# Routed rows placed in halves of 64: 44 whole and 8 mixed tiles in place of 55

**Profiler page.** How to read it: one execution, slowest core, us unless ns; L and a number is a source line. 1 busy time by engine, 2 the same in 40 slices (tenths; PEclk the granted TensorE clock), 3 DMA queues, 4 the chain that set the end, 5 groups by cost and what they waited for, 6 DMA issues and landing times.

```text
span 812.3 us, 18233 instructions
## 1 busy us (share of the span) xinstructions
PE 737.1 (91%) x6299; PEld 457.5 (56%) x6300; DVE 492.1 (61%) x946; ACT 313.7 (39%) x611; POOL 348.4 (43%) x375
## 2 busy tenths in 40 slices
PE   0098898989999999999999979999999999999995
PEld 0088886754564646555454545656565666666552
DVE  7999478869675748568754425554444444444443
ACT  6977344362351524353333313332323232323231
POOL 2279663111640213100377634555545454555433
PEclk9999999999999999999999989999999999999998
DMA  7266481240821253965515286978968767686754
GB/s 289 59 180 125 86 294 36 79 116 1 211 62 58 72 141 99 234 148 162 144 52 165 53 209 141 178 128 141 141 135 124 147 121 147 129 137 130 126 94 60
DMA packets 124795, 104.67 MB, mean 129 GB/s; under 512 B 92896, under 2 KB 93024, under 8 KB 124096
## 3 DMA queue, kind: packets, MB, share of 16 engines
q1 hardware_dynamic: 96960, 46.26, 25.1%
q0 software_dynamic: 15248, 33.73, 22.1%
q10 hardware_dynamic: 12528, 23.86, 10.5%
HBM read 48.46 MB, written 28.15 MB: 94 GB/s over the span
## 4 chain that ended last, share of the span: by engine, by line
PE 76%; DVE 11%; DMA 5%; issue 4%; ACT 2%; POOL 1%; POOLq 0%; ACTq 0%; DVEq 0%
PE PS L2334 11%; PE PS L2335 11%; PE PS L2336 11%; PE PS L1264 9%; PE PS L1266 9%; PE PS L1265 9%; PE PS L726 6%; DMA out_dram<-work 2%; PE PS L2357 2%; PE PS L885 1%; PE PS L1481 1%; PE PS L1419 1%; DVE work L927 1%; DVE big L1629 1%; DVE work L1634 1%
## 5 line engine op out<-in xcount | busy, mean ns | idle before, releaser
L2334 PE MATMUL PS<-big,work 128*128 x493 | 166.1, 337 | 5.7 <-DMA work<-big 3.8
L2335 PE MATMUL PS<-big,work 128*128 x493 | 166.1, 337 | 0.0
L2336 PE MATMUL PS<-big,work 128*128 x493 | 166.0, 337 | 0.0
L2506 POOL DMA_INDIRECT out_dram<-work x55 | 87.3, 1588 | 113.5 <-DMA out_dram<-work 71.9
L2399 ACT ACTIVATE work<-PS 128x768 f16<-128x768 f16 x55 | 44.6, 811 | 164.1 <-PE PS L2357 161.0
L2448 DVE SCALAR_TENSOR_TENSOR work<-work 128x352 f16<-128x352 f32 x55 | 32.2, 585 | 88.6 <-ACT work L2406 88.6
L1884 POOL DMA_INDIRECT slots_dram<-work x48 | 48.9, 1020 | 79.8 <-DVE work L2250 61.4
L2490 POOL DMA_INDIRECT big<-x_dram,work x55 | 56.4, 1026 | 45.9 <-POOL work L2487 44.8
L2334 PEld LDWEIGHTS PS<-big,work 128*128 128x128 f16 x493 | 48.5, 98 | 40.9 <-issue 7.3
L2336 PEld LDWEIGHTS PS<-big,work 128*128 128x128 f16 x493 | 48.5, 98 | 36.3
L2335 PEld LDWEIGHTS PS<-big,work 128*128 128x128 f16 x493 | 48.4, 98 | 33.6
(11 more groups left out here) (296 smaller groups left out, 1617.4 us busy)
## 6 DMA issues: line engine op xcount, KB each, us to landing
big<-in_weights ACTq DMA_DIRECT2D x33, 272.0 KB, 3.3
work<-in_weights ACTq DMA_DIRECT2D x31, 272.0 KB, 3.1
x_dram<-big SPq DMA_DIRECT2D x24, 256.0 KB, 3.1
out_dram<-big SPq DMA_DIRECT2D x24, 256.0 KB, 2.9
work<-in_shared ACTq DMA_DIRECT2D x20, 256.0 KB, 4.5
work<-big POOLq DMA_DIRECT2D x5, 512.0 KB, 5.7
big<-big SPq DMA_DIRECT2D x4, 384.0 KB, 4.7
big<-in_shared SPq DMA_DIRECT2D x1, 1280.0 KB, 13.1
```

Of the source, the lines that this page charges most:

```text
L2334: pe.matmul(out, x_high, w_high, start=start, stop=False)
L2335: pe.matmul(out, x_high, w_low, start=False, stop=False)
L2336: return pe.matmul(out, x_low, w_high, start=False, stop=stop)
L2506: pool.indirect_dma_start(out_d, bass.IndirectOffsetOnAxis(ap=S_NUM[u][:, 0:1], axis=0), YO[u], None, compute_op=ALU.add).then_inc(s_add[u ...
```

**Old kernel.**

- time, median of 3: 811.88 us (811.82 to 811.89)
- the profiled execution: span 812.3 us, 0.4 us above the median
- TensorE busy: 737.1 us, 91% of the span
- VectorE, ScalarE, GpSimd busy: 492.1, 313.7, 348.4 us
- the chain that ended last: PE 76%, DVE 11%, DMA 5%, issue 4%
- first and last matmul of the routed tiles: starts at 474.6 and 804.6 us
- TensorE idle before the routed products: 5.7 us, of which 3.8 for the DMA that turns the rows
- granted clock, 480 to 780 us: 1.00

**Reference program.**

```python
h = hidden_states.reshape(-1, H)                       # 3072 x 512
scores = jax.nn.softmax(h @ gate_weight.T, axis=-1)    # 8 experts
topk_w, topk_i = _group_limited_topk(scores)           # 2 experts for each row
wmat = (one_hot(topk_i, N_EXPERTS) * topk_w[..., None]).sum(axis=1)
g = jnp.einsum('th,nfh->ntf', h, gate_w)               # F = 352
u = jnp.einsum('th,nfh->ntf', h, up_w)
e = jnp.einsum('ntf,nhf->nth', jax.nn.silu(g) * u, down_w)
routed = jnp.einsum('nth,tn->th', e, wmat)
shared = jax.nn.silu(h @ sh_gate_w.T) * (h @ sh_up_w.T) @ sh_down_w.T
return routed + shared                                 # and the residual h
```

**Patch.** The list is sorted in halves of 64. An expert with n halves gets whole tiles, one half in a mixed tile of its own (tile 12 + e, second half) and, where n leaves one over, an extra half that is put into the first half of some mixed tile. Slots are first counted in a list without the mixed tiles and then moved to where they lie.

```diff
-SLOT_TILES = (2 * ROWS + E * (P - 1)) // P          # 55
+PART = P // 2
+MIXED_TILES = E
+MIXED0 = 12
+MIXED1 = MIXED0 + MIXED_TILES
+WHOLE_TILES = whole_tiles()                         # 44
+SLOT_TILES = WHOLE_TILES + MIXED_TILES
+SLOT_WORDS = 4
```

A slot has four words in place of two (the row for a first choice, the row, the weight, the row for a second choice). On VectorE the counts have 22 steps in place of 9, the slots 12 in place of 7, the table 23 in place of 9 (part of it shown), and the offsets 15 in place of 10:

```diff
         def route_table():
+            v.tensor_scalar(SLT, SL, 1.0 / PART, 1.0 / (2 * PART) - 0.5 - A_ROWS / PART, ALU.mult, ALU.add).then_inc(did("fl"), 1)
+            v.tensor_scalar(SH0, SL, float(P * MIXED0), float(P * MIXED_TILES), ALU.is_ge, ALU.mult).then_inc(did("sa"), 1)
+            v.tensor_scalar(SH1, SL, float(A_ROWS), float(-P * (SLOT_TILES - MIXED0)), ALU.is_ge, ALU.mult).then_inc(did("sb"), 1)
+            own()
...
+            v.scalar_tensor_tensor(SL, SLT, float(PART), SL, ALU.mult, ALU.add).then_inc(did("sl"), 1)
+            own()
+            v.tensor_tensor(SL, SL, SH0, ALU.add).then_inc(did("sl2"), 1)
```

A mixed tile's products go to the two halves of the output's partitions, each with its own weights:

```diff
+            def passes_mixed(out, x_high, x_low, w_high, w_low, start, stop):
+                parts = [slice(g * PART, (g + 1) * PART) for g in range(2)]
+                for g, at in enumerate(parts):
+                    pe.matmul(out[at], x_high[:, at], w_high[g], start=start, stop=False)
+                for g, at in enumerate(parts):
+                    pe.matmul(out[at], x_high[:, at], w_low[g], start=False, stop=False)
+                for g, at in enumerate(parts):
+                    mm = pe.matmul(out[at], x_low[:, at], w_high[g], start=False, stop=stop)
+                return mm
```

Rows of two experts can be the same row, so a mixed tile is added twice, first choices and then second ones; its result has a buffer of its own, and rows not meant go to spare rows:

```diff
+            def scatter_mixed(t):
+                n = t - MIXED0
+                if n % 4 == 0:
+                    for u in range(2):
+                        pool.wait_ge(s_add[u], (t + 1 - u) // 2 * 16)
+                pool.wait_ge(routed.y, t + 1)
+                choice(t, 0)
+                if n % 4 == 3:
+                    pool.wait_ge(s_first, (n + 1) * 16)
+                    for k in range(t - 3, t + 1):
+                        choice(k, 1)
...
-            turns = (SLOT_TILES - ahead - 4) // 4
+            for t in range(4, MIXED0):
+                gather(0, t + ahead)
+                scatter(0, t)
+            for t in range(MIXED0, MIXED1):
+                gather(0, t + ahead)
+                scatter_mixed(t)
+            gather(0, MIXED1 + ahead)
+            scatter(0, MIXED1)
+            first = MIXED1 + 1
+            turns = (SLOT_TILES - ahead - first) // 4
```

More of the change, by code:

```diff
@@ L30, with whole_tiles @@
 NB = NSH + E
-SLOT_TILES = (2 * ROWS + E * (P - 1)) // P
+PART = P // 2
+def whole_tiles():
+    most = 0
+    for used in range(2, E + 1):
+        parts = (2 * ROWS + used * (PART - 1)) // PART
+        for odd in range(used + 1):
+            even = used - odd
+            whole = (parts - (parts - odd) % 2 - odd - 2 * even) // 2
+            most = max(most, whole - (E - even) // 2)
+    return most
+MIXED_TILES = E
[4 more added lines that the diff above has]
+SLOT_WORDS = 4
+NPLACE = SLOT_TILES + MIXED_TILES
+A_ROWS, B_ROWS = P * WHOLE_TILES, P * WHOLE_TILES + PART * MIXED_TILES
 HALF = N
@@ L111 @@
 LATE, NLATE = columns([
-    ("ident", P), ("before", P), ("ones", P), ("rank_g", EG), ("rank_e", E), ("one_e", E), ("slot_tile", SLOT_TILES), ("others", SLOT_TILES), ("token", NT), ("scan", E * NT), ("minus_half", NT), ("w_scale", 1),
+    ("ident", P), ("before", P), ("ones", P), ("rank_g", EG), ("rank_e", E), ("one_e", E), ("place", NPLACE), ("others", SLOT_TILES), ("token", NT), ("b_rows", E), ("scan", E * NT), ("minus_half", NT), ("w_scale", 1),
 ])
@@ L153, in rope_table, with places @@
     return table
+def places():
+    tile = np.arange(SLOT_TILES)
+    whole = np.where(tile < MIXED0, tile, np.where(tile < MIXED1, 0, tile - MIXED_TILES))
+    return np.concatenate([2 * whole, 2 * WHOLE_TILES + np.arange(MIXED_TILES)])
 def late_table():
@@ L166, in pad_table @@
 def pad_table():
-    pad = np.zeros((P, SLOT_TILES, 2), np.uint32)
-    pad[:, :, 0] = ROWS + np.arange(P)[:, None] + np.arange(SLOT_TILES) % 2 * P
+    pad = np.zeros((P, SLOT_TILES, SLOT_WORDS), np.uint32)
+    pad[:, :, 1] = ROWS + np.arange(P)[:, None] + np.arange(SLOT_TILES) % 2 * P
+    for word in (0, 3):
+        pad[:, :, word] = ROWS + np.arange(P)[:, None] + np.arange(SLOT_TILES) * P
     return pad.reshape(P, -1)
@@ L786, in build @@
         TOT, INCL = small(E, NT), small(E, NT)
-        NTILE, TINCL, BASE = small(E), small(E), small(E)
-        SL, SLT, PAY = small(2, NT), small(2, NT), small(2 * NT, 2)
+        HALVES_OF, WHOLE, EXTRA, WHOLE_END, EXTRA_END, LAST_ROW = (small(E) for _ in range(6))
+        WHOLE_BY, EXTRA_BY, WHOLE_PLACES, EXTRA_PLACES, AFTER = small(E), small(E), small(E), small(E), small(1)
+        SL, SLT = small(2, NT), small(2, NT)
+        PAY = cut(work, log_at, 2 * NT, SLOT_WORDS)
+        SH0, SH1, SH2 = (TMP.rearrange("p t e -> p (t e)")[:, k * 2 * NT:(k + 1) * 2 * NT].rearrange("p (k t) -> p k t", k=2) for k in range(3))
         IDX = SLT.bitcast(U32)
         ident16 = small(P // 2).bitcast(F16)
-        EXPT, EOFF = small(SLOT_TILES), small(SLOT_TILES).bitcast(I32)
-        SLOTS = small(SLOT_TILES, 2)
+        EXPT, EOFF = small(NPLACE), small(NPLACE).bitcast(I32)
+        SLOTS = small(SLOT_TILES, SLOT_WORDS)
         G_NUM = [small(2).bitcast(U32) for _ in range(4)]
@@ L807, in build @@
         assert st_at[0] <= WORK
-        EXPC = cut(work, sc_at, SLOT_TILES, E)
+        EXPC = cut(work, sc_at, NPLACE, E)
+        EXPC2 = cut(work, sc_at + NPLACE * E, MIXED_TILES, E)
+        ROWS_OF = cut(work, sc_at + NPLACE * E + MIXED_TILES * E, 4, NPLACE)
+        assert NPLACE * E + MIXED_TILES * E + 4 * NPLACE <= 6 * NT * E
+        Y_MIXED = [cut(big, SHARED0 + k * D, D) for k in range(MIXED_TILES)]
+        assert MIXED_TILES * D <= BLK
         X = [cut(big, HT0 + slot_of(0, 2) * D + u * D, D) for u in range(4)]
@@ L2118, in build @@
             + [f"{x}{k}" for k in "01" for x in ("max_", "eq_", "rk_", "mrk_", "sel_", "out_")] + ["sel"]
-            + ["tot", "before", "incl", "nt", "nt2", "nt3", "tincl", "base", "base2", "excl", "exclb", "slot"]
-            + ["p0", "r0", "p1", "r1", "t", "t2", "t3", "i56", "idx", "tok0", "tok1", "w0", "w1", "cmp", "exp", "expc", "same", "landed", "exp2", "exp7", "block", "block7", "eoff"])
+            + ["tot", "before", "incl", "nt", "nt2", "nt3", "wh", "wh2", "wh3", "ex", "ex2", "wend", "eend", "after", "wpl", "lrow", "epl", "wby", "eby", "eby2", "eby3", "wby2",
+               "excl", "rank", "past", "last", "lastd", "atb", "slot0", "slot"]
+            + ["p0", "r0", "p1", "r1", "fl", "sa", "sb", "fl2", "sab", "sc", "fl3", "sabc", "sl", "sl2", "t", "t2", "t3", "spare0", "spare1", "i56", "idx"]
+            + ["tok0", "tok1", "own0", "own1", "w0", "w1",
+               "cmp", "exp", "cmp2", "expr", "exps", "expw", "expx", "expc", "same", "landed", "exp2", "exp7", "block", "block7", "eoff"])
         ro_a = steps("ro_a", ["exp"])
@@ L2203, in route_counts, with whole_number @@
             own()
-            nc.vector.tensor_scalar(NTILE, INCL[:, :, NT - 1], 1.0 / P, 0.5 - 1.0 / (2 * P), ALU.mult, ALU.add).then_inc(did("nt"), 1)
+            v = nc.vector
+            def whole_number(x, steps):
+                own()
+                v.tensor_scalar(x, x, MAGIC, None, ALU.add).then_inc(did(steps[0]), 1)
+                own()
+                v.tensor_scalar(x, x, MAGIC, None, ALU.subtract).then_inc(did(steps[1]), 1)
+                own()
+            v.tensor_scalar(HALVES_OF, INCL[:, :, NT - 1], 1.0 / PART, 0.5 - 1.0 / (2 * PART), ALU.mult, ALU.add).then_inc(did("nt"), 1)
@@ L2214, in route_counts @@
             own()
-            nc.vector.tensor_scalar(BASE, BASE, float(P), None, ALU.mult).then_inc(did("base2"), 1)
+            v.tensor_tensor_scan(EXTRA_END, lc("one_e"), EXTRA, 0.0, ALU.mult, ALU.add).then_inc(did("eend"), 1)
+            v.tensor_scalar(AFTER, WHOLE_END[:, E - 1:E], float(WHOLE_TILES), 2.0, ALU.max, ALU.mult).then_inc(did("after"), 1)
+            v.tensor_scalar(WHOLE_PLACES, WHOLE_END, 2.0, None, ALU.mult).then_inc(did("wpl"), 1)
+            v.tensor_scalar(LAST_ROW, WHOLE, float(P), float(PART), ALU.mult, ALU.add).then_inc(did("lrow"), 1)
@@ L2217, in route_slots @@
+            own()
+            v.tensor_tensor(EXTRA_BY, EXTRA_BY, WHOLE_BY, ALU.subtract).then_inc(did("eby3"), 1)
+            v.tensor_tensor(WHOLE_BY, WHOLE_BY, lc("b_rows"), ALU.subtract).then_inc(did("wby2"), 1)
         def route_slots():
@@ L2222, in route_slots @@
             own()
-            nc.vector.tensor_tensor(INCL, INCL, BASE.unsqueeze(2).broadcast_to([P, E, NT]), ALU.add).then_inc(did("exclb"), 1)
+            v = nc.vector
+            per_expert = lambda x: x.unsqueeze(1).broadcast_to([P, NT, E])
+            v.tensor_tensor(MS, MS, INCL.rearrange("p e t -> p t e"), ALU.add).then_inc(did("rank"), 1)
             own()
-            nc.vector.tensor_tensor(SC, MS, INCL.rearrange("p e t -> p t e"),
-                            ALU.add).then_inc(did("slot"), 1)
```

(97 more changed lines are left out.)

57 lines of the change are left out of this document (45 added, 12 removed).

**Outcome.** Run time went up by 0.68%.

The kernel after takes 820.01 us (median of 7 runs, 816.15 to 823.59) against 812.22 us for the kernel before in the same comparison (median of 7, 811.82 to 817.69): 1.0068 of the time, 95% interval 1.0042 to 1.0094 (the two medians by themselves would give 1.0096). It is slower by 0.7%, where about 1.2% faster was forecast. The profiled execution took 820.01 us, with a span of 818.3 us.

A forecast was written before the change was run, and what follows sets the result against it. The prediction took TensorE to bound the routed stage. It summed 811.9 − 17.6 + 2.4 + 2 + 2 + 1 = 801.7 us and said 802.5 us, range 797 to 811.

The forecast's parts named there:

- TensorE bounds the routed stage: Routed stage: tiles start 5.86 us apart with hardly a wait, so 52 tiles for 55 save 17.6 us.
- Half-width matmuls run in pairs: Eight mixed tiles: paired half-width matmuls overlap; 0.3 us per tile for 33 extra weight loads, +2.4 us.
- The slot arithmetic puts off the first slot write by 7 us: Ahead of the first slot write: added small steps delay it some 7 us, about 2 us counting in full.
- the 5.0 us of waits that a later start was to absorb: GpSimd's 48 slot writes: early waits for TensorE of 2.08 + 1.65 + 1.27 us would absorb part of the later start.
- VectorE's fuller queue, 1 us: Shared stage: 1 us allowed for VectorE's fuller queue.
- The two terms of 2 and 1 us: Later slot writes, 2 us reaching the first tile, and VectorE's fuller queue in the shared stage, 1 us.
- GpSimd stops twice: Fourth and eighth mixed tile: waiting for first adds, then four more, delays gathers some 10 us; 2 us allowed.
- The strongest way to the other side: Mixed tiles: paired f16 matmuls do not overlap, 44 us more, about 843 us; slower of any kind given 0.11.

**Why the prediction was wrong.**

**Main cause.** The change made the kernel slower because a mixed tile is added twice with a wait in between, and that work stands in GpSimd's queue ahead of the gathers and adds of the tiles that follow. At the fourth and the eighth mixed tile GpSimd got to its next gather 16.4 and 14.3 us after an add, in place of 2.6 us. Three tiles' rows came late; TensorE waited 12.7 us for them and lost 7.4 us more behind the waits, at a granted clock of 0.56 to 0.92, 20.1 us in all. That is more than the 17.6 us that three tiles fewer save. (With 3.5 us for the mixed tiles and 2.85 us at the start the sum would be 8.9 us slower. The spans differ by 6.0 us, as the kernel before had 2.8 us of short stops of its own in the routed tiles.) With the wait and the second adds left out the kernel took 801.0 us (the floor in what follows), against 820.0 us with them; relative to the kernel before, timed beside each, 0.9844 and 1.0068.

| first adds waited for | second adds | time, us |
|---|---|---|
| no | no | 801.04 |
| yes | no | 802.17 |
| no | yes, elsewhere, spread out | 801.34 |
| yes | yes, four at a time | 820.01 |

Neither part costs anything worth naming by itself: the gathers' lead covers a halt of 8.2 us with 1.6 us of waiting left, and two adds for each tile just fit its 6.1 us. Together, one behind the other, they use up the lead. Nor does the number of bytes added explain it, as the third row has them all. That row differs from the fourth in more than the missing wait, for the second adds go to another array and are not four in a row; four in a row without a wait, and the same array with the adds spread out, were not run. What this does not leave open is the way to TensorE: with every add and wait of the fourth row in place, and only a longer lead and more result buffers against them, the kernel took 807.2 us.

The length of the transfers has a part in it. From gather to first product the three late tiles took 7.1, 12.3 and 13.1 us. An estimate from these rows: with 7.1 us for each, the second and third would have been in time, and 8.1 of the 12.7 us of waits would not have been there. Why transfers take 12 us behind a halt is not settled. It is not the second adds alone, as one took 12.1 us behind the halt where they were left out.

**Point by point.**

- *TensorE bounds the routed stage, and three tiles fewer are worth 3 × 5.86 = 17.6 us.* Right: whole tiles keep the step of 5.86 us, and the floor of 801.0 us is what is left of it after the two costs below.
- *Half-width matmuls run in pairs, 0.3 us more for a mixed tile, 2.4 us in all.* Right: the trace shows two such matmuls every 0.15 us and 6.08 us for a tile, 0.22 us more. With the passage from whole to mixed tiles it made 3.0 us in the kernel without the wait and the second adds, and 3.5 us in the kernel after. This is in line with the Trainium skill, "TensorE: Matmul & The Clock Gate", section "Why this matters for your kernels", which says that matmuls with few output partitions overlap when their outputs lie in different column groups. Its example has 32 output partitions, this trace has 64.
- *The slot arithmetic puts off the first slot write by 7 us, and 2 us of that arrive at the first tile.* Near in size, 5.6 us and 2.85 us (first routed matmul at 477.45 for 474.60 us), but the 2.85 us came another way, given in the next point. VectorE's steps without a wait between them started about 0.1 us apart, not 0.2. And of the 5.0 us of waits that a later start was to absorb, 3 × 0.3 us is the gap that stands between any two writes, so 4.1 us could be absorbed. An estimate from the rows: had TensorE not stood still, the seventh write would have come at about 408.0 us, 1.1 us later than before.
- *VectorE's fuller queue, 1 us.* Too small, and it was the term that counted: with the new arithmetic in VectorE's queue TensorE stood still for 2.87 us in the shared stage (at 400.91 us), which it did not before. GpSimd's slot writes wait for TensorE's progress at fixed places, and the last two that had to wait came exactly 2.87 us later than before (405.89 for 403.02, 409.77 for 406.90 us), and so did everything behind them; TensorE's idle time ahead of the first routed matmul stayed the same (3.73 and 3.76 us). The two terms of 2 and 1 us were right in sum by luck.
- *GpSimd stops twice; that puts off gathers by some 10 us against a lead of two to three tiles; I allow 2 us.* This is the step that failed. The mechanism was named and its size missed, tenfold: 20.1 us. The halt was 13.8 us longer than a usual step, not 10 (6.6 us of waiting and 7.2 us for four adds). It was weighed as one halt against one lead, but the second came before GpSimd had caught up with the first. The way of the rows was left out of the weighing: up to 13.1 us from a gather to the first product, against 7.9 us for tile 0. And TensorE did not take up again at full clock after its waits of 3.6 to 4.7 us: from 605 to 625 us the granted clock lay at 0.56 to 0.92.
- *The strongest way to the other side: pairs that do not overlap, 843 us.* It did not happen. The other side was reached by the way for which 2 us had been allowed.

**How the delay gets to TensorE.** There are two ways. Late rows are the first. With gathers issued seven tiles ahead in place of five no row was late, and still the kernel took 816.3 us: the add of tile 20 was issued only at 633.7 us, so VectorE waited 14.5 us for a result buffer (two serve in turn, and each is free only when its add has landed), and TensorE 10.1 us for VectorE. With four result buffers but the old lead it took 819.1 us, rows late as ever. With both it took 807.2 us (ratio to the kernel before 0.9938, 0.9905 to 0.9972), with every add and every wait in place. That confirms the cause and makes the change pay, if with less than half of what the floor of 801 us offers.

The wait itself cannot be struck out, as a row can be first choice in one mixed tile and second choice in another. The Trainium skill, "DMA: Bandwidth & Descriptors", section "Rules for kernel authors", says that an accumulating DMA beside another access of the same bytes can lose a write, and that one has to wait for the earlier one's semaphore; no run here shows that.

**What is open.** Of the 6 us between 807.2 and 801.0 us the trace shows where they lie, in four steps of TensorE behind the second halt that took 5.9 us more, 3.8 us of it waits for rows and VectorE; why the rows took up to 11.6 us there is not known, and the same holds for the 12 to 13 us in the kernel after. The difference of the longer lead alone (816.3 us) from the kernel after is not clear by the times, whose intervals (0.9991 to 1.0070 and 1.0042 to 1.0094) overlap; that TensorE's waits changed place rests on the traces. The kernel before itself took 806.7 to 816.9 us in 17 of 19 runs on the second chip (820.4 and 821.3 us in the other two), so differences of 1 us between these kernels mean nothing.

**What to carry to other kernels.**

When a queue that serves a bound engine gets a halt, add up its whole block (wait, transfers issued behind it, and the way of the next transfer), compare it with the lead in the queue, and ask whether the backlog is worked off before the next halt comes. A lead that covers a wait and a lead that covers extra issues may not cover the two in a row; spread over the tiles, with no wait among them, the extra issues cost nothing, where four at a time behind a wait cost 19 us. A longer lead for the loads helped only once there were more buffers on the way out too, because the late engine held up both ends. And look for engines that wait on the bound engine's progress: extra steps on VectorE, put where TensorE had no slack, moved TensorE and all that waits for it by the same 2.87 us.

**What the runs showed of the hardware.**

- Two half-width f16 matmuls of 352 columns into the two halves of the output's partitions ran side by side with different weights, at 0.15 us for the pair; a tile of 66 half-width matmuls cost only 0.22 us more than one of 33 full-width ones.
- Three waits of 3.6 to 4.7 us cost 6.5 to 6.9 us each, as the granted clock fell to 0.56 in the worst five microseconds behind one. Waits of 2.0 and 1.3 us, in the kernel with the longer lead and more result buffers, left it at 1.00.
- Two indirect adds of 128 rows and one gather took GpSimd 6.14 us of its queue, even with nothing to wait for.
- From the issue of a gather to the first product with its rows it took 7.1 us for one tile and 13.1 us for another 30 us later in the same execution.
